# Mixture-of-experts kernel on one core: 31 expert tiles of 256 rows and 9 of 128 in place of 39 of 256

## Chip, core and metric

The kernel runs on 1 core of one Trainium2 chip. The metric is the device time of one execution in microseconds, and for a comparison the median of several executions of each kernel on the same chip.

## What is computed

The input is x, 4 sequences of 1024 tokens, 256 numbers each (4096 token rows). First a linear attention with 16 heads, causal over buckets of 64 tokens, then a layer norm of its sum with x. Then a mixture of experts and a second layer norm:

```python
logits = xf @ router_w.T + router_b
routing = softmax(logits)
sel_w, sel_idx = top_k(routing, 2)
sel_w = sel_w / sel_w.sum(axis=-1, keepdims=True)
shared_out = _ffn(xf, shared_w1, shared_b1, shared_w2, shared_b2)
for w1, b1, w2, b2, we in experts:            # 8 experts
    acc += we[:, None] * _ffn(xf, w1, b1, w2, b2)
x = layernorm(xf + shared_out + acc)
```

Here `_ffn` is gelu(x @ w1.T + b1) @ w2.T + b2 with 1024 hidden units. Each token goes to 2 of the 8 experts, so that the experts see 8192 rows in all, in lists whose lengths are known only when the kernel runs.

## The kernel before, in words

**Precision.** Each factor of the large products is split into a high and a low bf16 half; a product is three matmuls (high x high, high x low, low x high).

**Stage A (0 to 203 us)** walks over 32 blocks of 128 tokens. It computes attention and the first layer norm, stores the normalised rows twice in DRAM (as bf16 halves for the second stage, `token_rows_split`; as float32 with the shared bias added, `residual_rows`), loads the weights of all nine networks chunk by chunk into SBUF and splits them. In each step SyncE also issues one transfer that writes zeros into `slot_rows_split`, and two in seven of the last eight steps: 39 in all. Each list of an expert is later stored there in places that are multiples of 256 rows, and what no token fills must be zero. There are 39 x 256 = 9984 slots (line 40).

**Stage B** is a loop over tiles of 256 rows, 55 in the whole: 11 tiles of token rows through the shared network (`HEAD`), 39 tiles of slots through their expert (`SLOT_TILES`), and the last 5 shared tiles, among which the final layer norm of the first 11 is done. In a tile:

- TensorE, first layer (line 603): for each of 8 blocks of 128 hidden units 6 matmuls, weights loaded, 256 token columns moving. Then the second layer (line 622): for each block 3 products, each for 2 halves of 128 rows; here the hidden rows are loaded and 256 columns of weights move. 48 matmuls and 48 weight loads in each layer.
- For slots, TensorE's sequencer reads the tile's expert number (line 591) and works out the address of each weight block by register operations. These are rows `PEldq FUSED_REGOPS` in the trace; `ISA` in the excerpts of the order below. They are run by the sequencer that also issues the matmuls.
- ScalarE: a GELU for each block out of PSUM (line 723), and for each pair of blocks the high half by a copy to bf16 (line 711). VectorE: the low half by a subtraction (line 949, `low`). The second layer waits at each pair for its low half (`s_lo`), and the GELU of a pair waits for the low half two pairs back, which frees its buffer.
- VectorE then adds the bias or the residual row (lines 967, 977) and for slots multiplies with the gate (line 981). For slots GpSimd has taken token number and gate from two columns of the slot row (`extract`, lines 1107, 1109) and adds the rows into `residual_rows` by an indirect DMA for each half (line 1121). It waits for the adds of the tile before ahead of the next extraction.
- SyncE loads by a transposing DMA the tile two ahead once its buffer is free (`load_XT`, line 372), then the two columns, then the expert's bias row.

**The router's arithmetic** is on VectorE (lines 870 to 943), where every operation waits for the one before. It lies between the pieces of the first shared tiles: `ranks` and `count` behind the second and third low half of tile 0, `place` (the slot of each token, line 920 on) behind its fourth, and `experts` (the expert of each tile, line 938 on) behind the fourth low half of tile 1. `place` releases GpSimd, which scatters the 8192 rows to their slots by 64 indirect DMAs while the shared tiles run. All of these must have landed before the first slot tile is loaded. The tables that `count` and `experts` compare with are columns of `const` (C_THR, C_J).

```python
tile(0, 0, None, {1: (ranks,), 2: (count,), 3: (place,)})
tile(1, 1, None, {3: (experts,)})
```

## Time and profile before

| | |
|---|---|
| median of 3 runs | 807.51 us (807.48 to 809.8) |
| profiled execution, its time | 807.86 us |
| its span, first to last instruction | 805.7 us |
| TensorE matmul record busy | 775.2 us, 96% |
| ScalarE, VectorE, GpSimd busy | 473.1, 378.2, 414.5 us |
| chain that ended last | TensorE 89%, VectorE 4% |
| granted TensorE clock, mean | 0.990 |

The page of the profile divides the span in 40 slices. TensorE is at 9 tenths or more in nearly all of them; the queues of DMA are at 7 to 9 tenths up to 315 us and at 4 tenths from there. The record of a matmul has a modelled end, so a full record is no proof of a full array; starts are measured, and the distance between them is what the text counts with.

### The profile page before, as it was taken

The numbers are of one execution on the slowest core, as the hardware profiler recorded it, in microseconds if no ns is written. First come the engines' busy times: TensorE is split into PE (matmuls) and PEld (weight loads), VectorE is DVE, ScalarE is ACT, GpSimd is POOL, SyncE is SP. The second block draws the span as 40 slices with busy tenths as digits, with TensorE's granted clock in tenths as the row PEclk, the third lists the DMA queues.
The fourth block names the chain that finished last, engine by engine and source line by source line (L and its number), as shares of the span: only waits on it lengthen the run. The fifth ranks groups of instructions, "written<-read, shape, count | busy, mean of one in ns | idle before, by whom it ended". The sixth has DMA issues, their size and how long they took to land.

```text
span 805.7 us, 22979 instructions
## 1 busy us (share of the span) xinstructions
PE 775.2 (96%) x6628; PEld 650.6 (81%) x6629; DVE 378.2 (47%) x1012; ACT 473.1 (59%) x1033; POOL 414.5 (51%) x470
## 2 busy tenths in 40 slices
PE   5999999998799999999999999999999999999986
PEld 3777777776688888888888888888888888888875
DVE  4666666675743333343433433433343343333574
ACT  4788787886355555555555555555555555555564
POOL 2878787887077883133344433333334344433364
PEclk9999999999799999999999999999999999999998
DMA  7777787896389994234444444433444444343853
GB/s 234 232 246 248 229 245 242 263 278 182 106 248 253 272 262 123 58 59 63 65 65 65 65 57 56 63 59 61 64 65 65 65 65 56 57 62 51 234 118 119
DMA packets 141331, 109.20 MB, mean 136 GB/s; under 512 B 76016, under 2 KB 129776, under 8 KB 141296
## 3 DMA queue, kind: packets, MB, share of 16 engines
q1 hardware_dynamic: 126992, 90.08, 42.6%
q0 software_dynamic: 14304, 18.69, 14.3%
q8 instruction: 18, 0.29, 0.2%
q14 instruction: 17, 0.14, 0.1%
HBM read 49.60 MB, written 44.71 MB: 117 GB/s over the span
## 4 chain that ended last, share of the span: by engine, by line
PE 89%; DVE 4%; issue 2%; POOL 2%; ACT 1%; DMA 1%; SPq 0%; DVEq 0%; POOLq 0%; ACTq 0%
PE bank L603 34%; PE bank L622 33%; PE bank L516 8%; PE bank L507 5%; PE bank L576 3%; PE bank L566 2%; PE bank L547 1%; DVE region L993 1%; DVE region L949 1%; PE bank L527 1%; PE bank L536 1%; PE bank L542 1%; DMA const<-in_const 1%; POOL region L1139 1%; ACT region L711 1%
## 5 line engine op out<-in xcount | busy, mean ns | idle before, releaser
L723 ACT ACTIVATE region<-bank,b 128x256 f32<-128x256 f32 x440 | 206.6, 470 | 266.4 <-PE bank L603 222.0
L603 PE MATMUL bank<-region,weights 128*128 128x256 bf16 x2640 | 300.7, 274 | 1.8 <-DVE logits L786 0.3
L622 PE MATMUL bank<-weights,region 128*128 (+1 forms) x2640 | 299.4, 273 | 3.1 <-DVE region L949 3.0
L603 PEld LDWEIGHTS bank<-region,weights 128*128 (+1 forms) x2640 | 256.5, 98 | 39.6 <-issue 6.4
L622 PEld LDWEIGHTS bank<-weights,region 128*128 128x128 bf16 x2640 | 255.3, 98 | 38.3 <-DVE region L949 5.6
L949 DVE TENSOR_TENSOR region<-region 128x512 bf16<-128x512 f32 x220 | 152.9, 695 | 231.4 <-ACT region L711 231.3
L1121 POOL DMA_INDIRECT residual_rows<-region,row_slot x78 | 124.5, 1596 | 158.5 <-DVE region L981 142.5
L711 ACT ACTIVATE region<-region 128x512 bf16<-128x512 f32 x220 | 136.9, 622 | 1.7
L1107 POOL TENSOR_SCALAR row_slot<-mark,const 128x1 int32<-128x1 f32 x78 | 30.3, 395 | 117.3 <-DMA residual_rows<-region,row_slot 103.6
L516 PE MATMUL bank<-region 128*128 128x512 bf16 (+1 forms) x384 | 69.5, 332 | 7.8 <-DMA const<-in_const 7.8
L1053 POOL TENSOR_TENSOR weights<-region,weights 128x1152 f32 (+1 forms) x32 | 75.9, 2373 | 0.0
L1093 POOL DMA_INDIRECT slot_rows_split<-region,slot_i x64 | 66.3, 1035 | 18.1 <-issue 14.9
L977 DVE TENSOR_TENSOR region<-bank,region 128x256 f32<-128x256 f32 x78 | 29.5, 420 | 83.7 <-PE bank L622 83.7
L516 PEld LDWEIGHTS bank<-region 128*128 128x128 bf16 x384 | 38.2, 105 | 25.9 <-DMA const<-in_const 7.5
L507 PE MATMUL bank<-region 128*128 128x136 f32 x256 | 45.7, 301 | 2.0 <-ACT region L688 1.4
L507 PEld LDWEIGHTS bank<-region 128*128 128x128 f32 x256 | 34.0, 189 | 16.4 <-issue 8.6
L694 ACT ACTIVATE weights<-region 128x1152 f32 (+1 forms) x32 | 37.3, 1164 | 2.2 <-DMA region<-in_ffn 2.1
L576 PE MATMUL bank<-region 128*128 128x256 f32 x128 | 33.0, 380 | 0.6 <-ACT region L662 0.6
L668 ACT ACTIVATE region<-region 128x256 f32<-128x256 f32 x32 | 13.3, 417 | 33.2 <-DVE region L780 33.2
L1059 POOL TENSOR_TENSOR region<-region,const 128x1 f32<-128x1 f32 x32 | 17.6, 549 | 27.9 <-DVE region L774 27.9
L1048 POOL TENSOR_TENSOR region<-region 128x256 bf16<-128x256 f32 x32 | 21.4, 670 | 16.0 <-ACT region L644 14.3
L758 DVE TENSOR_TENSOR region<-bank,const 128x272 f32<-128x272 f32 x60 | 26.5, 441 | 4.8 <-PE bank L507 3.7
(103 smaller groups left out, 569.9 us busy)
## 6 DMA issues: line engine op xcount, KB each, us to landing
region<-in_ffn SPq DMA_DIRECT2D x32, 576.0 KB, 4.8
slot_rows_split<-zero SPq DMA_DIRECT2D x39, 258.0 KB, 4.6
region<-token_rows_split SPq DMA_DIRECT2D x16, 512.0 KB, 6.5
region<-residual_rows SPq DMA_DIRECT2D x27, 256.0 KB, 6.9
region<-in_b SPq DMA_DIRECT2D x39, 128.0 KB, 3.2
region<-in_xT SPq DMA_DIRECT2D x16, 256.0 KB, 4.4
region<-in_x SPq DMA_DIRECT2D x32, 128.0 KB, 4.6
token_rows_split<-region SPq DMA_DIRECT2D x32, 128.0 KB, 4.3
```

The lines of the kernel that those rows point to most:

```text
L507: mm = pe.matmul(ctx_ps[:, g, :], ek[k % 2][r][:, g * P:(g + 1) * P], vx[k % 2][:, g, :], start=(k == 0 and r == 0 and g == 0), stop=(k == ...
L516: mm = pe.matmul(out, xs[k % 2][:, xp * KC + c, :], wqkv[wp][:, c, lo:hi], start=(n == 0 and c == 0), stop=(n == len(terms) - 1 and c == K ...
L576: mm = pe.matmul(WO[:, 0:D], attnT[k % 2][:, g * P:(g + 1) * P], wout[:, g, :], start=(g == 0), stop=(g == KC - 1))
L603: mm = pe.matmul(H[f % 4][:, 0:TILE], weights(part * ALL_W + c * FF + f * P, P), XT[p][:, xpart * KC + c, :], start=(m == 0 and c == 0), s ...
L622: mm = pe.matmul(Y[h][:, 0:D], src[:, f, h * P:(h + 1) * P], w2, start=(f == 0 and part == 0 and src is hh), stop=(f == FC - 1 and src is hl))
L694: act.activation(w_part(t, 0), stage[k % 2], ACT.Copy).then_inc(s_wh, 1)
L711: act.activation(hh[:, 2 * g:2 * g + 2].rearrange("p f n -> p (f n)"), hf[g % 2], ACT.Copy)\
L723: act.activation(hf[f // 2 % 2][:, f % 2 * TILE:(f % 2 + 1) * TILE], H[f % 4][:, 0:TILE], ACT.Gelu_apprx_tanh, bias=bias).then_inc(s_g, 1)
L949: dve.tensor_tensor(hl[:, 2 * g:2 * g + 2].rearrange("p f n -> p (f n)"), hf[g % 2], hh[:, 2 * g:2 * g + 2].rearrange("p f n -> p (f n)"), ...
L1053: pool.tensor_tensor(w_part(t, 1), stage[k % 2], w_part(t, 0), ALU.subtract).then_inc(s_wl, 1)
L1093: pool.indirect_dma_start(slot_d, bass.IndirectOffsetOnAxis(ap=slot_i[:, c, k:k + 1], axis=0), sc_f[q][:, t, :], None).then_inc(st_sc[q], 16)
L1121: pool.indirect_dma_start(res_d, bass.IndirectOffsetOnAxis(ap=idx_s[p][:, h:h + 1], axis=0), yo[p][:, h, :], None, compute_op=ALU.add).the ...
```

## The change

Slots are counted in positions of 128 rows. A list gets as many tiles of 256 as it fills beyond their first half, and where one more half is needed it lies in a tile of 128. So many positions suffice for any lists: (8192 + 8 x 127) / 128, 71. The kernel computes 31 full tiles (`FULL`) and then 9 single ones (`SINGLE`), 9088 slots. `tile`, `high`, `low`, `outputs`, `extract` and `add_rows` take the number of halves; each engine's loop over slots has 31 tiles in it and just outside, and a second loop of two single tiles a turn follows. A single tile's semaphores count as much as a full tile's. The zeros are written by 32 transfers of 573 columns a partition in place of 39 of 516.

```diff
@@ -40,12 +40,17 @@
-SLOT_TILES = TOP * N_TOK // TILE + EXPERTS - 1
-SLOTS = SLOT_TILES * TILE
+POSITIONS = (TOP * N_TOK + EXPERTS * (P - 1)) // P
+SINGLE = EXPERTS + 1
+FULL = (POSITIONS - SINGLE) // 2
+SLOT_TILES = FULL + SINGLE
+SLOTS = POSITIONS * P
...
+ZERO = -(-POSITIONS * ROW // 2 // TILES)
...
@@ -301,10 +309,20 @@
-            with loop(eng, HEAD + 2, TAIL - 1, 2) as i0:
+            with loop(eng, HEAD + 2, HEAD + FULL - 1, 2) as i0:
                 for j in range(2):
                     tile(i0 + j, (HEAD + j) % 2, i0 + (j - HEAD))
-            tile(TAIL - 1, (TAIL - 1) % 2, SLOT_TILES - 1)
+            tile(HEAD + FULL - 1, (HEAD + FULL - 1) % 2, FULL - 1)
+            tile(HEAD + FULL, (HEAD + FULL) % 2, FULL, 1)
+            with loop(eng, HEAD + FULL + 1, TAIL, 2) as i0:
+                for j in range(2):
+                    tile(i0 + j, (HEAD + FULL + 1 + j) % 2, i0 + (j - HEAD), 1)
...
@@ -348,9 +366,10 @@
-                    sp.dma_start(one(zero_v, t), zero[:]).then_inc(st_zero, 16)
-                    if isinstance(t, int) and TILES - BT <= t < SLOT_TILES - BT:
-                        sp.dma_start(zero_v[t + BT], zero[:]).then_inc(st_zero, 16)
...
+                    sp.dma_start(part, zero[:, 0:width]).then_inc(st_zero, 16)
...
@@ -600,8 +634,8 @@
-                            mm = pe.matmul(H[f % 4][:, 0:TILE], weights(part * ALL_W + c * FF + f * P, P),
-                                           XT[p][:, xpart * KC + c, :],
+                            mm = pe.matmul(H[f % 4][:, 0:halves * P], weights(part * ALL_W + c * FF + f * P, P),
+                                           XT[p][:, xpart * KC + c, 0:halves * P],
...
@@ -618,7 +652,7 @@
-                        for h in range(2):
+                        for h in range(halves):
                             mm = pe.matmul(Y[h][:, 0:D], src[:, f, h * P:(h + 1) * P], w2,
...
@@ -1095,39 +1165,46 @@
+            def add_rows(n, p, then_halves=2, halves=2):
...
-                for h in range(2):
-                    wait(pool, s_yo, 2 * n + (2 * HEAD + h + 1))
+                for h in range(halves):
+                    wait(pool, s_yo, 2 * n + (2 * HEAD + (h + 1) * (2 // halves)))
```

In VectorE's `count`, `place` and `experts` the arithmetic of the two kinds of tile is added. `place` before and now:

```diff
-                then(dve.tensor_tensor(et(excl), et(excl), base_e.unsqueeze(2).to_broadcast([P, EXPERTS, TILES]),
-                                       ALU.add))
...
+                then(dve.tensor_tensor(te(upto), te(tmp), each(from_e), ALU.is_ge))
+                then(dve.tensor_tensor(te(upto), te(upto), each(jump_e), ALU.mult))
+                then(dve.tensor_tensor(te(tmp), te(tmp), each(base_e), ALU.add))
+                then(dve.tensor_tensor(tmp, tmp, upto, ALU.add))
```

TensorE, from the end of a full tile's second layer into the next tile's first layer, in the kernel before (L591 reads the expert's number, L603 is the first layer, L622 the second, `ISA` a register operation, 128x256 the size of the result; the number ahead of x is that of equal rows in a line):

```order
L622 MATMUL bank<-weights,region 128x256 x4
L256 REGISTER_ALU
L256 COMPARE_AND_BRANCH
L591 TENSOR_LOAD expert_i
L591 ISA x2
L603 ISA
L603 MATMUL bank<-region,weights 128x256
L603 ISA
L603 MATMUL bank<-region,weights 128x256 x3
L603 ISA
```

And in the changed kernel, from the last full tile into the first single one, where the lines are 625, 637 and 656:

```order
L656 ISA
L656 MATMUL bank<-weights,region 128x256 x4
L625 TENSOR_LOAD expert_i
L625 ISA x2
L637 ISA
L637 MATMUL bank<-region,weights 128x128
L637 ISA
L637 MATMUL bank<-region,weights 128x128 x3
L637 ISA
```

The first layer keeps each of its rows, with 128 columns in place of 256. The second layer of a single tile, on to the loop behind it:

```order
L656 ISA
L656 MATMUL bank<-weights,region 128x256
L656 ISA
L656 MATMUL bank<-weights,region 128x256 x2
L264 UNCONDITIONAL_BRANCH
L264 ISA
L625 TENSOR_LOAD expert_i
L625 ISA x2
L252 ISA x2
L637 ISA
```

It has one or two matmuls behind each register operation where a full tile has two or four.

VectorE, from tile 0's fourth low half (L949) to the slots as whole numbers (L930), in the kernel before:

```order
L949 TENSOR_TENSOR region<-region 128x512
L920 SCALAR_TENSOR_TENSOR small<-const,small 128x8
L921 TENSOR_TENSOR small<-small 128x8
L922 TENSOR_SCALAR small<-small 128x8
L923 TENSOR_TENSOR region<-region,small 128x256
L926 TENSOR_TENSOR region<-region 128x256
L928 TENSOR_TENSOR region<-region 128x256
L929 TENSOR_REDUCE slot_f<-region 128x32
```

The same place in the changed kernel, up to the operation that stood at L926 (now L971) and the four behind it:

```order
L960 TENSOR_SCALAR small<-small 128x8
L961 TENSOR_SCALAR small<-small 128x8
L962 SCALAR_TENSOR_TENSOR small<-small 128x8
L963 TENSOR_SCALAR small<-small 128x8
L964 TENSOR_TENSOR small<-small 128x8
L965 TENSOR_SCALAR small<-small 128x8
L971 TENSOR_TENSOR region<-region 128x256
L972 TENSOR_TENSOR region<-region,small 128x256
L973 TENSOR_TENSOR region<-region,small 128x256
L974 TENSOR_TENSOR region<-region,small 128x256
L975 TENSOR_TENSOR region<-region 128x256
```

Nine operations of 8 elements (three more stand at L957 to L959) are there in place of three; one of 256 elements is gone ahead of L971, and four are new behind it.

## Rows read from the trace of the kernel before

**Rows 1.** Busy time by stretch, 326.43 to 740.57 us.

```profile
core 0: us, PE busy (x) PEld busy (x) DVE busy (x) ACT busy (x) POOL busy (x), PEclk, DMA share, GB/s
326.43:740.57 414.14, 412.38 (x3747) 361.11 (x3745) 157.47 (x310) 220.14 (x468) 155.17 (x187) 1.00 0.41 62
```

**Rows 2.** The chain of waits, from 300 us: start, length, what.

```profile
300.39 5.24 PE bank L622 x48
```

**Rows 3.** Waits of the weight loads, 330 to 720 us: total, times, longest.

```profile
PEld bank L603 <- issue: 6.4, 18, 0.4
```

**Rows 4.** Line 603, 506.5 to 517.3 us: ns min/median/max, first and last start.

```profile
L603 PE MATMUL bank<-region,weights x48: 272/273/273, 507.2 to 512.3; 128*128 128x256 bf16 x48
L603 PEldq FUSED_REGOPS  x32: 46/46/46, 506.9 to 511.4; - x32
```

**Rows 5.** Lines 622 (501.0 and 506.5 us on) and 603 (517.2 us on).

```profile
L622 PEldq FUSED_REGOPS  x16: 46/46/46, 501.4 to 505.8; - x16
...
L622 PEldq FUSED_REGOPS  x16: 46/46/46, 511.7 to 516.3; - x16
...
L603 PEldq FUSED_REGOPS  x32: 46/46/46, 517.8 to 522.3; - x32
```

**Rows 6.** Groups of instructions with shapes apart: busy, mean ns | idle before.

```profile
L723 ACT ACTIVATE region<-bank,b 128x256 f32<-128x256 f32 x440 | 206.6, 470 | 266.4 <-PE bank L603 222.0 <-DVE region L949 40.1
L711 ACT ACTIVATE region<-region 128x512 bf16<-128x512 f32 x220 | 136.9, 622 | 1.7
L644 ACT ACTIVATE region<-region 128x256 bf16<-128x256 f32 x32 | 13.7, 428 | 4.1 <-DMA region<-in_xT 4.1
L949 DVE TENSOR_TENSOR region<-region 128x512 bf16<-128x512 f32 x220 | 152.9, 695 | 231.4 <-ACT region L711 231.3
```

**Rows 7.** Timeline of GpSimd: start, length, what [idle before].

```profile
509.40 1.62 POOL L1121 DMA_INDIRECT residual_rows<-region,row_slot  x1 [3.01 <-DVE region L981]
...
515.99 0.56 POOL L1107 TENSOR_SCALAR row_slot<-mark,const 128x1 int32<-128x1 f32 x2 [3.10 <-DMA residual_rows<-region,row_slot]
```

**Rows 8.** Timeline of VectorE, 218 to 236 us.

```profile
218.38 0.29 DVE L916 TENSOR_REDUCE small<-region 128x8 f32<-128x128 f32 x1
218.71 0.69 DVE L949 TENSOR_TENSOR region<-region 128x512 bf16<-128x512 f32 x1
219.31 0.17 DVE L920 TENSOR_TENSOR_SCAN small<-const,small 128x8 f32<-128x8 f32 x1
...
221.05 0.42 DVE L928 TENSOR_TENSOR region<-region 128x256 f32<-128x256 f32 x1
...
222.99 0.75 DVE L967 TENSOR_TENSOR region<-bank,region 128x256 f32<-128x256 f32 x2
224.82 0.69 DVE L949 TENSOR_TENSOR region<-region 128x512 bf16<-128x512 f32 x1 [1.08 <-ACT region L711]
...
228.44 0.74 DVE L949 TENSOR_TENSOR region<-region 128x512 bf16<-128x512 f32 x1 [1.12 <-ACT region L711]
...
235.30 0.69 DVE L949 TENSOR_TENSOR region<-region 128x512 bf16<-128x512 f32 x1 [2.23 <-ACT region L711]
```

**Rows 9.** Timeline of TensorE: tile 1's second layer.

```profile
226.87 5.40 PE L622 MATMUL bank<-weights,region 128*128 128x256 bf16 x48
```

**Rows 10.** Timeline of SyncE's queue: the first slot load.

```profile
312.47 1.23 SPq L372 DMA_TRANSPOSE region<-slot_rows_split  x1
```

**Rows 11.** Busy time by stretch in stage A, columns as in rows 1.

```profile
140.00:180.00 40.00, 39.83 (x293) 29.40 (x292) 27.14 (x98) 32.64 (x77) 33.84 (x35) 1.00 0.90 272
```

**Rows 12.** Waits from 740 us on.

```profile
DVE region L967 <- DMA region<-residual_rows: 2.5, 1, 2.5
```

**Rows 13.** Busy time by stretch around a fall of the clock; line 603 from 213.3 us.

```profile
209.00:213.00 4.00, 1.21 (x7) 0.99 (x8) 3.73 (x11) 0.00 (x0) 0.00 (x0) 1.00 0.83 244
213.00:216.00 3.00, 3.00 (x17) 2.18 (x15) 1.61 (x4) 2.11 (x5) 0.00 (x0) 0.51 0.11 40
...
L603 PE MATMUL bank<-region,weights x15: 413/421/422, 213.1 to 216.1; 128*128 128x256 bf16 x15
```

More of the change, by code:

```diff
@@ L584, in _, with tile @@
             steps_A(pe, step)
-            def tile(i, p, n, ranks=False):
+            def tile(i, p, n, halves=2, ranks=False):
                 if n is None:
@@ L703, in _, with high @@
             act.activation(r_tmp[1], r_tmp[0], ACT.Exp).then_inc(s_rexp, 1)
-            def high(i, g):
+            def high(i, g, halves):
                 wait(act, s_g, 8 * i + 2 * g + 2)
@@ L903, in ranks @@
                 dve.tensor_copy(tmp, PRE[:, 0:n_te]).then_inc(s_ranked, 1)
-            n_e, end_e, base_e = col[5][:, 0:EXPERTS], col[6][:, 0:EXPERTS], col[7][:, 0:EXPERTS]
+            n_e, odd_e, end_e, base_e, from_e, jump_e, last_e = (
+                small[:, (5 + i) * TILES:(5 + i) * TILES + EXPERTS] for i in range(7))
             def count():
@@ L933, in experts @@
             def experts():
-                for lo in range(0, SLOT_TILES, TILES):
-                    n = min(TILES, SLOT_TILES - lo)
-                    a = te(small[:, 8 * TILES:8 * TILES + n_te])[:, 0:n, :]
+                whole = single_m[:, 0:WHOLE]
+                for lo in range(0, WHOLE, TILES // 2):
+                    n = min(TILES // 2, WHOLE - lo)
+                    a = te(small[:, 12 * TILES:12 * TILES + n_te // 2])[:, 0:n, :]
                     then(dve.tensor_tensor(a, end_e.unsqueeze(1).to_broadcast([P, n, EXPERTS]),
@@ new lines, in experts, with each @@
+                own, number, any_, pair_ = (single_f[:, i * SINGLE:(i + 1) * SINGLE] for i in range(4))
+                m = single_m[:, SINGLE * EXPERTS:2 * SINGLE * EXPERTS].rearrange("p (q e) -> p q e", e=EXPERTS)
+                def each(ap):
+                    return ap.unsqueeze(1).to_broadcast([P, SINGLE, EXPERTS])
+                then(dve.tensor_tensor(m, const[:, C_POS:C_POS + SINGLE].unsqueeze(2).to_broadcast([P, SINGLE, EXPERTS]),
+                                       each(last_e), ALU.is_equal))
@@ new lines, in experts @@
+                then(dve.tensor_tensor(m, m, each(odd_e), ALU.mult))
+                then(dve.tensor_reduce(any_, m, X, ALU.add))
+                then(dve.tensor_tensor(m, m, each(const[:, C_J:C_J + EXPERTS]), ALU.mult))
+                then(dve.tensor_reduce(number, m, X, ALU.add))
+                for k in range(2):
+                    n = (SINGLE + 1 - k) // 2
+                    then(dve.tensor_copy(own[:, k:SINGLE:2], whole[:, FULL:FULL + n]))
+                then(dve.tensor_scalar(any_, any_, -1.0, 1.0, ALU.mult, ALU.add))
@@ L943, in experts, with low @@
+                then(dve.tensor_tensor(own, own, any_, ALU.mult))
+                then(dve.tensor_tensor(expert_f[:, FULL:SLOT_TILES], own, number, ALU.add))
                 dve.tensor_copy(expert_i[:], expert_f[:]).then_inc(s_experts, 1)
-            def low(i, g):
+            def low(i, g, halves):
                 wait(dve, s_hh, 4 * i + g + 1)
-                dve.tensor_tensor(hl[:, 2 * g:2 * g + 2].rearrange("p f n -> p (f n)"), hf[g % 2],
-                                  hh[:, 2 * g:2 * g + 2].rearrange("p f n -> p (f n)"), ALU.subtract)\
-                    .then_inc(s_lo, 1)
@@ L1004, in shifts, with tile @@
                     .then_inc(s_shift2, 1)
-            def tile(i, p, n, between={}, own=None):
+            def tile(i, p, n, halves=2, between={}, own=None):
                 for g in range(4):
-                    low(i, g)
+                    low(i, g, halves)
                     for part in between.get(g, ()):
                         part()
-                outputs(i, p, n, own)
+                outputs(i, p, n, own, halves)
             def first(tile):
@@ L1020, in first @@
                 gates()
-                tile(0, 0, None, {1: (ranks,), 2: (count,), 3: (place,)})
-                tile(1, 1, None, {3: (experts,)})
+                tile(0, 0, None, between={1: (ranks,), 2: (count,), 3: (place,)})
+                tile(1, 1, None, between={3: (experts,)})
                 tile(2, 0, None)
```

169 lines of the change are left out of this document (107 added, 62 removed).

## The prediction

> **What bounds the kernel now.** Start with the engine totals and the stretch that the change rebuilds [rows 1]: from 326.4 us, where the first tile of expert rows starts, to 740.6 us, where the last has ended, TensorE's record is busy 412.4 of 414.1 us at a granted clock of 1.00, VectorE 157, ScalarE 220, GpSimd 155. The chain of waits has one layer behind the other, 48 matmuls in 5.24 us each, with nothing between [rows 2]. That is 0.109 us a matmul of 256 columns and 10.48 us a tile; 414.1 us over 39 tiles is 10.62.
>
> The missing 0.14 us is the first clue to what bounds a smaller tile. The waits of the weight loads [rows 3] hold 6.4 us in 18 pieces of "issue", one for each turn of the two-tile loop: there TensorE waits for its own sequencer. So look at the sequencer. In one first layer [rows 4] it runs 32 register operations (the weights of an expert lie at an address that is worked out for nearly each matmul), the first at 506.9, the last at 511.4: 31 steps in 4.5 us, 0.145 us each, waits' arithmetic included. The matmuls of this layer run 507.2 to 512.3, behind it. The sequencer needs 4.5 us for what the array needs 5.24 for; it is hidden by 0.7 us and no more.
>
> **The slots, term by term.** The 78 half tiles of now become 71: 31 tiles as before, and 9 of 128 rows. Rows alone would give 7 half tiles x 5.24 = 37 us. But the single tile keeps the instruction list of the first layer: 48 matmuls, 48 weight loads, 32 register operations, on 128 columns each. Only the second layer loses half of its matmuls, 48 to 24 of 256 columns, and none of its 16 register operations, as the excerpts of TensorE's order show. So I cost the single tile by both clocks.
>
> By the array: a matmul of 128 columns costs at most half of 0.109 us, plus a share that does not shrink: some 0.055; 48 x 0.055 + 24 x 0.109 = 5.3 us.
> By the sequencer: first layer 4.5 us; 0.3 to the second layer's first operation (511.4 to 511.7); 15 steps x 0.145 = 2.2; then the fixed part between tiles (loop branch, read of the expert's number, check): last operation 505.8, next tile's first 506.9, 1.1 us; over the loop's edge 516.3 to 517.8, 1.5 us [rows 5]; mean 1.3. Sum 4.5 + 0.3 + 2.2 + 1.3 = **8.3 us**.
> By the chain of ScalarE and VectorE, which turns the first layer into two bf16 halves: for a pair of blocks GELU, copy (the high half) and subtraction (the low half). They take 0.47, 0.62 and 0.70 us now [rows 6]. For half the columns: the copy 0.43 and the subtraction 0.42, from operations of 256 elements [rows 6, 8], and a GELU of 128 near 0.37 (the copy falls by 0.19 for 256 elements, so by 0.1 for 128). ScalarE: 2 x 0.37 + 0.43 = 1.17 us a pair, the sequencer 8 steps x 0.145 = 1.16. They are even; by the second layer the last low half is ready about 0.2 us before it is asked for. I take no wait, and +0.5 us a tile as the bad end.
> By GpSimd: a full tile's first scatter-add issues at 509.40 and the next extraction starts at 515.99, two issues later; with one issue fewer (1.62 us and the 0.3 before it) and one conversion of two, it is done about 6 us after the rows are ready [rows 7]. Covered by 8.3.
>
> The largest is the sequencer, so 8.3 us. From the first single's start to the next shared tile's (fixed addresses, no read): 8 x 8.3 + (4.8 + 24 x 0.109) = 66.4 + 7.4 = 73.8 us. The 31 full tiles take 31 x 10.62 = 329.2. Together 403.0 against 414.1: **-11.1 us**. Bounds: 7.1 us a tile if only ScalarE, VectorE and GpSimd bind (-22), 8.8 us if the low halves come late too (-6.6).
>
> The Trainium skill, "TensorE: Matmul & The Clock Gate", section "Back-to-back issue gap", puts a sustained load-and-multiply pair at N = 128 at about 81 ns. By it the first layer would take 3.9 us, a single tile about 6.5, and the sum would be near 782 us. The trace has no bf16 matmul of 128 columns; what it has is the sequencer's 4.5 us.
>
> **The router's arithmetic.** VectorE works out the places between its pieces of shared tiles 0 and 1, each small operation waiting for the one before. Prices are the operation and the 0.03 to 0.04 us to the next [rows 8]: 0.20 us for 8 elements (0.17 long), 0.32 for 128 (0.29), 0.46 for 256 (0.42). The count's comparison grows from 128 to 256 elements (+0.14) and gets a second sum (+0.32): +0.46 ahead of tile 0's last low half, which ends at 219.40; it is asked for 12 matmuls before the layer ends, and the layer ends a first layer ahead of 226.87 [rows 9]: 226.87 - 5.24 - 1.31 = 220.3. Hidden, by 0.4 us. The placing gains six operations of 8 elements (+1.2) and four of 256 (+1.84), and loses one (-0.49): +2.55. So tile 0's output, at 222.99, comes at 226.0, and tile 1's first low half ends at 227.35, not 225.51: 1.84 late. Tile 1's second layer starts at 226.87. ScalarE's fifth GELU reuses the buffer that this low half frees, so the whole chain shifts by 1.84: the third low half, 229.18, comes at 231.0, with 24 matmuls (2.6 us) behind it; the layer ends at 233.7 in place of 232.1. **+1.6 us.** Bounds: 0.6 (only the first low half is late) to 3.0 (all of the VectorE time on the path).
> The experts' numbers cost 19 operations for 6, 1.8 us to 4.5 us, starting at 231.9: done at 236.4. Tile 1's output follows them, then tile 2's first low half at 237.1, which would come at 235.30 + 1.6 = 236.9 anyway. Price 0.2 at most; the cover is the 2.2 us in which VectorE waits for ScalarE [rows 8].
> GpSimd's scatters start 3 us later. Their last store has let the first slot load go at 312.47 [rows 10]; that load is wanted at 326.4. Hidden, 10 us to spare; the same for SyncE's queue, where the wait for the places stands ahead of tile 3's load.
>
> **Zero rows, constants, loads.** 39 zeroing transfers of 258 KB become 32 of 287, so the busiest steps of the first stage lose one of two and the others grow by 11%. With two zeroings in many of its steps the stretch from 140 us has its 16 queues busy 0.90 and TensorE's record full [rows 11]; 29 KB more in a step with one is less than that. 0, bounds +-0.5. The slot loads of singles are issued two tiles ahead as before and are half the size. Zero.
> **Tail.** The last tile of the slots has one scatter-add, 1.9 us less before the residual rows are read. The first own tile waited for these rows [rows 12], but TensorE's second layer ended only 0.3 us before they came: -0.3, bounds -1.5 and 0.
>
> **Sum.** -11.1 + 1.6 + 0.1 + 0 - 0.3 = -9.7 from the profiled execution's 807.86 us, which is 0.35 above the median of 807.51: 798.2, and by the median 797.8. I say **798**.
>
> **Rivals.**
> *The array sets the pace.* If the sequencer's 0.145 us is a pace that it takes because its queue is full and it is not needed sooner, singles run faster. Against: the steps keep one distance whether one or three matmuls stand between two operations, and the 18 waits for issue [rows 3]. ScalarE's and VectorE's chain binds then: first low half 2.5 us into the tile, three more at 1.28, the last 12/2 matmuls: 7.1 us. Nine of them save 11 us more: 787. Chance 0.09.
> *The clock falls (the slower side).* The array streams 48 x 0.053 + 24 x 0.107 = 5.1 us of each 8.3. The lower clock (1.2 GHz of 2.4) was granted behind a stretch in which the record was busy 1.21 of 4.00 us [rows 13]. At it, 15 matmuls of 256 columns take 3.0 us, 0.214 each. A single is then 48 x 0.107 + 24 x 0.214 = 10.3 us, 2 us over the sequencer, and low halves and GELUs come later. Nine cost 18 us more: 816; slower than now once over half of their time is at that clock. For it: gaps behind each small matmul that no stage of now has for 70 us. Against: a matmul starts every 0.1 us, so the record stays busy throughout, and the first stage, which mixes matmuls of 8 to 512 columns, keeps 1.00 [rows 11]. Chance 0.06. The Trainium skill, the same page, section "HAM oscillation — how this bites in real kernels", tells of thin matmul kernels that fall back to half rate in their waits; what it describes is idle for a transfer, and the rows here show none.
> *The low halves come late.* ScalarE's fixed time is larger than I take, each group of the second layer waits, 8.8 us or more a tile, router +3: 803 to 806. Chance 0.12.
> *The edit does not act*: all 71 positions are computed whatever the lists hold, so the times do not depend on the data. Under 0.01.
>
> **The numbers.** The forecast's own case (794 to 802) has 0.72. The range takes in the late low halves and leaves out the two far rivals: 793 to 805. A measurement here can tell 0.3%, 2.4 us: faster 0.91, same 0.03, slower 0.06.
>
> **What would show it.** Right: TensorE from first single to first shared tile 74 us; register operations 32 and 16 a single, still 0.145 apart, matmuls starting in groups behind them; waits for "issue" at 603's counterpart in the tens of us; clock 1.00. Tile 1's second layer ending 1.6 us later. Wrong: singles near 7 us with no such waits (first rival); a clock of 0.5 in that stretch (second); the second layer of singles waiting for the subtraction (third).

## The result and the profile after

The changed kernel took **801.18 us** (median of 4 runs, 800.42 to 801.71) where the kernel before took 807.62 on the same chip: ratio 0.9907, 95% interval 0.9891 to 0.9923. That is faster, inside the range of 793 to 805, and 3.2 us above the forecast of 798. A second comparison of the same two kernels (an experiment below) gave 799.32 against 808.43: 0.9889, interval 0.9872 to 0.9906.

The profiled execution took 801.53 us, its span is 799.7 us. Cut at the first matmul of each tile, the two spans differ like this (us):

| stretch | before | after | difference | forecast |
|---|---|---|---|---|
| stage A, up to the first shared tile | 203.65 | 205.11 | +1.46 | 0 |
| shared tile 0 | 17.98 | 17.99 | 0 | 0 |
| shared tile 1 | 10.48 | 12.49 | +2.01 | +1.6 |
| shared tile 2 | 10.48 | 10.73 | +0.25 | +0.1 |
| shared tiles 3 to 10 | 83.84 | 83.84 | 0 | 0 |
| slots: 39 tiles, or 31 and 9 | 414.14 | 329.12 + 74.02 | -11.00 | -11.1 |
| own tiles 0 to 3 of the last five | 46.31 | 46.34 | 0 | 0 |
| last tile, to the end of the span | 18.84 | 20.06 | +1.22 | -0.3 |

The busy time by stretch, core 0 (stretch: its length, then the busy time of PE, PEld, DVE, ACT and POOL with their instructions, granted clock, share and rate of DMA), for the 31 full tiles and for the 9 single ones (both stretches are set 0.15 us behind the first matmul of their tiles):

```profile
330.31:659.44 329.13, 327.71 (x2980) 287.93 (x2978) 125.00 (x246) 175.22 (x372) 117.67 (x149) 1.00 0.41 61
659.44:733.46 74.02, 67.29 (x650) 49.51 (x648) 22.82 (x56) 35.49 (x108) 20.82 (x26) 1.00 0.33 52
```

TensorE's record, full to 412.4 of 414.1 us before [rows 1], now has 6.7 us of gaps in 74 us, though the record of a small matmul (219 ns, below) is far longer than the 96 ns from one start to the next. The clock stays at 1.00. In one single tile, the first layer's line and the second layer's from 708.5 us on:

```profile
L637 PEld LDWEIGHTS bank<-region,weights x48: 95/96/99, 709.2 to 713.7; 128*128 x48
L637 PE MATMUL bank<-region,weights x48: 219/223/228, 709.2 to 713.7; 128*128 128x128 bf16 x48
L637 PEldq FUSED_REGOPS  x32: 46/46/46, 709.1 to 713.6; - x32
```

```profile
L656 PEld LDWEIGHTS bank<-weights,region x24: 95/97/98, 714.0 to 716.4; 128*128 128x128 bf16 x24
L656 PEldq FUSED_REGOPS  x16: 46/46/46, 713.9 to 716.1; - x16
```

```profile
L637 PEldq FUSED_REGOPS  x32: 46/46/46, 717.6 to 722.1; - x32
```

32 register operations in 4.5 us, the last matmul 0.1 us behind the last of them; 0.3 us on to the second layer's first; 16 in 2.2 us; 1.5 us over the loop's edge. The full tile's 4.5 us [rows 4] have not shrunk by anything. The waits from 655 to 733 us name it (engine, line and what it waited for: total us, times, longest):

```profile
PEld bank L637 <- issue: 9.2, 16, 1.3
...
PE bank L637 <- issue: 5.8, 8, 1.0
PEld bank L656 <- issue: 2.3, 11, 0.2
```

9.2 us in 16 waits for "issue" at the first layer, in 78 us; before it was 6.4 in 18, in 390 us [rows 3]. In the chain of waits (start, length, what) TensorE no longer follows itself without a gap:

```profile
705.89 2.81 PE bank L656 x24
708.70 0.47 issue
709.17 1.82 PE bank L637 x18
711.26 0.13 issue
711.38 0.42 ACT region L745
711.82 0.44 DVE region L1019
```

A second layer of 24 matmuls, the sequencer's turn, 18 matmuls of the next, and then the chain goes through ScalarE's copy and VectorE's low half. Inside the first layer the two paths are nearly equal: ScalarE works 2 x 0.36 + 0.41 = 1.1 us on a pair of blocks, and the sequencer's 8 register operations take 8 x 0.145 = 1.2. Shapes apart, from 655 to 733 us (busy, mean ns | idle time before, by what ended it):

```profile
L757 ACT ACTIVATE region<-bank,b 128x128 f32<-128x128 f32 x72 | 26.2, 364 | 39.1 <-PE bank L637 33.1 <-DVE region L1019 5.7
L1019 DVE TENSOR_TENSOR region<-region 128x256 bf16<-128x256 f32 x36 | 15.3, 426 | 36.4 <-ACT region L745 36.4
L745 ACT ACTIVATE region<-region 128x256 bf16<-128x256 f32 x36 | 14.7, 409 | 0.3
```

GELU 0.364, low half 0.426, copy 0.409 us, where 0.37, 0.42 and 0.43 were taken.

Now tile 1. TensorE's timeline after (start, length, what, idle before):

```profile
223.10 5.40 PE L637 MATMUL bank<-region,weights 128*128 128x256 bf16 x48
229.36 1.47 PE L656 MATMUL bank<-weights,region 128*128 128x256 bf16 x12 [0.85 <-DVE region L1019]
231.08 1.48 PE L656 MATMUL bank<-weights,region 128*128 128x256 bf16 x12 [0.25 <-DVE region L1019]
232.96 2.79 PE L656 MATMUL bank<-weights,region 128*128 128x256 bf16 x24 [0.40 <-DVE region L1019]
235.59 5.40 PE L637 MATMUL bank<-region,weights 128*128 128x256 bf16 x48
```

And VectorE's: tile 0's last low half, the end of the placing, tile 0's output, tile 1's first low half:

```profile
221.00 0.69 DVE L1019 TENSOR_TENSOR region<-region 128x512 bf16<-128x512 f32 x1
...
227.30 0.42 DVE L978 TENSOR_REDUCE slot_f<-region 128x32 f32<-128x256 f32 x1
227.87 0.75 DVE L1036 TENSOR_TENSOR region<-bank,region 128x256 f32<-128x256 f32 x2
228.53 0.68 DVE L1019 TENSOR_TENSOR region<-region 128x512 bf16<-128x512 f32 x1
```

Counted from tile 1's start (221.63 before, 223.10 after), the output comes at +4.77 in place of +1.36, and the low half starts at +5.43 in place of +3.19 [rows 8]. Counted between starts, the three waits of the second layer are 1.02, 0.41 and 0.57 us (the first start against 223.10 + 5.24, the others against 12 x 0.109 after the one before), and that is the 2.0 us. The idle times in brackets are shorter, 1.50 in sum, since they begin at a matmul's modelled end.

The end of the span is where the forecast had the wrong sign. VectorE's output of the last tile:

```profile
791.74 0.76 DVE L1036 TENSOR_TENSOR region<-bank,region 128x256 f32<-128x256 f32 x2 [1.84 <-DMA out<-region]
```

It waits 1.84 us for the store of own tile 2, from whose buffer it is to write again. That store was issued 12.0 us before the end and landed after 4.0 us; before, it took 2.4. The queues from 787.6 to 792.0 us:

```profile
q1 hardware_dynamic: 591, 0.57, 39.6%
q8 instruction: 1, 0.02, 2.1%
...
out<-region SPq DMA_DIRECT2D x2, 256.0 KB, 3.1
```

One packet of queue 8, "instruction", is on the way with the store: 16 KB of some engine's program, 1.5 us long, beginning 0.4 us after the store's issue. The trace of the kernel before has none at that place; there an earlier store, issued 1.3 us before the last tile's start, has such a packet 1.4 us behind its issue and lands after 3.85 us, but nothing waits for it. The pad experiments below are on this packet.

### The profile page after: what moved, and what is told of

Same layout as the page of the kernel before. It is cut to its first block, busy times and chain, and to the rows that moved or that the text cites. A ratio compares the mean times of both kernels' runs of the same rounds, so it can differ in the third digit from the quotient of the medians.

```text
span 799.7 us, 22790 instructions
## 1 busy us (share of the span) xinstructions
PE 760.8 (95%) x6493; PEld 628.5 (79%) x6509; DVE 373.6 (47%) x1025; ACT 463.5 (58%) x1045; POOL 400.0 (50%) x457
## 4 chain that ended last, share of the span: by engine, by line
PE 83%; DVE 7%; issue 4%; ACT 2%; POOL 2%; DMA 1%; SPq 0%; ACTq 0%; DVEq 0%; POOLq 0%
PE bank L637 31%; PE bank L656 30%; PE bank L550 8%; PE bank L541 5%; PE bank L610 3%; PE bank L600 3%; DVE region L1019 2%; ACT region L745 1%; PE bank L581 1%; DVE region L1063 1%; PE bank L561 1%; PE bank L570 1%; PE bank L576 1%; DMA const<-in_const 1%; ACT region L757 1%
## 5 line engine op out<-in xcount | busy, mean ns | idle before, releaser
L757 ACT ACTIVATE region<-bank,b 128x256 f32<-128x256 f32 (+1 forms) x448 | 203.2, 454 | 266.3 <-PE bank L637 218.5
L637 PE MATMUL bank<-region,weights 128*128 128x256 bf16 (+1 forms) x2688 | 300.8, 267 | 7.4 <-issue 5.8
L637 PEld LDWEIGHTS bank<-region,weights 128*128 (+1 forms) x2688 | 251.4, 98 | 52.4 <-issue 14.2
L656 PE MATMUL bank<-weights,region 128*128 (+1 forms) x2472 | 282.0, 273 | 5.5 <-DVE region L1019 4.6
L656 PEld LDWEIGHTS bank<-weights,region 128*128 128x128 bf16 x2472 | 237.2, 98 | 41.4 <-DVE region L1019 7.2
L1019 DVE TENSOR_TENSOR region<-region 128x512 bf16<-128x512 f32 (+1 forms) x224 | 146.2, 653 | 230.7 <-ACT region L745 228.5
L1192 POOL DMA_INDIRECT residual_rows<-region,row_slot x71 | 113.8, 1603 | 154.2 <-DVE region L1051 140.4
L745 ACT ACTIVATE region<-region 128x512 bf16<-128x512 f32 (+1 forms) x224 | 131.7, 588 | 1.8
L1177 POOL TENSOR_SCALAR row_slot<-mark,const 128x1 int32<-128x1 f32 x71 | 23.0, 330 | 122.1 <-DMA residual_rows<-region,row_slot 104.7
L550 PE MATMUL bank<-region 128*128 128x256 bf16 (+1 forms) x369 | 69.4, 332 | 8.5 <-DMA const<-in_const 7.8
L1129 POOL TENSOR_TENSOR region<-region,const 128x1 f32<-128x1 f32 x32 | 17.6, 551 | 28.6 <-DVE region L808 28.4
```

Of the source, the lines that this page charges most:

```text
L550: mm = pe.matmul(out, xs[k % 2][:, xp * KC + c, :], wqkv[wp][:, c, lo:hi], start=(n == 0 and c == 0), stop=(n == len(terms) - 1 and c == K ...
L637: mm = pe.matmul(H[f % 4][:, 0:halves * P], weights(part * ALL_W + c * FF + f * P, P), XT[p][:, xpart * KC + c, 0:halves * P], start=(m == ...
L656: mm = pe.matmul(Y[h][:, 0:D], src[:, f, h * P:(h + 1) * P], w2, start=(f == 0 and part == 0 and src is hh), stop=(f == FC - 1 and src is hl))
L745: act.activation(hh[:, 2 * g:2 * g + 2, 0:halves * P], hf[g % 2][:, :, 0:halves * P], ACT.Copy)\
L757: act.activation(hf[f // 2 % 2][:, f % 2, 0:halves * P], H[f % 4][:, 0:halves * P], ACT.Gelu_apprx_tanh, bias=bias).then_inc(s_g, 1)
L1019: dve.tensor_tensor(hl[:, 2 * g:2 * g + 2, 0:halves * P], hf[g % 2][:, :, 0:halves * P], hh[:, 2 * g:2 * g + 2, 0:halves * P], ALU.subtrac ...
```

## The experiments

The theory: the sequencer's register operations set the pace of the single tiles; of the 3.2 us over the forecast, a part is the router's arithmetic, a part the late store. The rivals: the array or the chain of ScalarE and VectorE sets the pace; the router's surplus is something else in the rebuilt start; the late store comes from the new order of loads and scatter-adds.

**x1_wide.** First layer of single tiles on all 256 columns, as in full tiles:

```diff
-mm = pe.matmul(H[f % 4][:, 0:halves * P], weights(part * ALL_W + c * FF + f * P, P),
-               XT[p][:, xpart * KC + c, 0:halves * P],
+mm = pe.matmul(H[f % 4][:, 0:TILE], weights(part * ALL_W + c * FF + f * P, P),
+               XT[p][:, xpart * KC + c, :],
```

> The changed kernel, with the first layer of the nine single tiles on 256 columns again (TensorE alone; ScalarE reads 128 of them). Sequencer theory: a single tile stays at 8.1 to 8.6 us, because the array needs 5.24 us for a layer whose register operations take 4.65, and 5.24 + 2.62 is still under 8.3; total 0 to +2 us against the changed kernel's 801.2. Array theory: half of the columns had saved 48 x 0.05 us a tile, so it gives back up to 2.4 us a tile, +20 us.

803.29 us, ratio 0.9939 (0.9922 to 0.9955). The singles take 77.01 in place of 74.02 us: twice the columns in 432 matmuls cost 3.0 us, not 20. A little over the band of 0 to 2; one tile shows why:

```profile
L637 PE MATMUL bank<-region,weights x48: 272/273/281, 692.7 to 697.8; 128*128 128x256 bf16 x48
L637 PEldq FUSED_REGOPS  x32: 46/46/46, 692.6 to 697.1; - x32
```

```profile
L656 PEldq FUSED_REGOPS  x16: 46/46/46, 697.4 to 699.9; - x16
```

The first layer's register operations run as before, but the array is now behind them (697.8 against 697.1), and in the second layer the sequencer takes 2.5 in place of 2.2 us; that it is held by the matmuls it has already issued is the likely reading, not shown apart. These 0.3 us in nine tiles are most of the 3.0. The array is no cause of the 8.2 us.

**x2_fixed.** Single tiles take the shared network's weights, at fixed addresses: no read of the expert's number, no register operations. The kernel so leaves out that each list needs its own expert, and its output is wrong.

```diff
-                if n is None:
+                fixed = n is None or halves == 1
+                if fixed:
                     base = EXPERTS * EW
...
-                    return W[:, base + o:base + o + width] if n is None else W[:, bass.ds(base + o, width)]
+                    return W[:, base + o:base + o + width] if fixed else W[:, bass.ds(base + o, width)]
```

> The changed kernel, with the single tiles' weights at the fixed address of the shared network on TensorE: no register operations, no read of the expert's number by its sequencer. The single tiles so compute the wrong expert. Sequencer theory: the next bound shows, the chain of GELU, copy and subtraction: 7.1 us a tile in place of 8.3, near 790 us in all. Array theory (5.3 us a tile already near what the array and the other engines allow at 8.3): no change, 801.

782.76 us, 0.9696 (0.968 to 0.9712). A single tile takes 6.38 us, 48 matmuls of the first layer 2.7 us from start to start:

```profile
682.49 2.84 PE L638 MATMUL bank<-region,weights 128*128 128x128 bf16 x48
685.17 0.82 PE L657 MATMUL bank<-weights,region 128*128 128x256 bf16 x6
686.25 0.83 PE L657 MATMUL bank<-weights,region 128*128 128x256 bf16 x6 [0.25 <-DVE region L1020]
687.51 1.53 PE L657 MATMUL bank<-weights,region 128*128 128x256 bf16 x12 [0.43 <-DVE region L1020]
688.88 2.84 PE L638 MATMUL bank<-region,weights 128*128 128x128 bf16 x48
```

The second layer waits for low halves, so here the chain of ScalarE and VectorE binds, as the first rival supposed, but at 6.4 and not 7.1 us. VectorE's last two low halves of this tile:

```profile
687.02 0.43 DVE L1020 TENSOR_TENSOR region<-region 128x256 bf16<-128x256 f32 x1 [0.84 <-ACT region L746]
687.73 0.43 DVE L1020 TENSOR_TENSOR region<-region 128x256 bf16<-128x256 f32 x1 [0.28 <-ACT region L746]
```

The first low half ends 2.44 us into the tile (684.50 + 0.43 against 682.49), as the estimate had it (2.5), and the next two follow at 1.26 us each (1.28). But the fourth follows at 0.71: both GELUs of its pair are done before the third low half ends, and the copy alone is left. That is what the 7.1 us had too much. Of a single tile's 8.2 us the sequencer's work beyond the chain is 1.8. The Trainium skill, "TensorE: Matmul & The Clock Gate", section "Back-to-back issue gap", has about 81 ns for a pair at N = 128; the trace does not agree on either side, with 2.68 / 48 = 56 ns here, where nothing holds the array, and 4.6 / 48 = 96 ns where the register operations do.

**x3_one_address.** The middle dose: single tiles read the expert's number, but their first layer uses one address for all six matmuls of a block, so that 8 register operations are left of 32. What the kernel leaves out is that the six need different weights.

```diff
-weights(part * ALL_W + c * FF + f * P, P)
+weights(part * ALL_W + c * FF + f * P if halves == 2 else f * P, P)
```

> The changed kernel, with one weight address for the six matmuls of a block in the first layer of single tiles (the three products and two halves of the contraction use one weight block, so it is left out that they differ): 8 register operations there in place of 32, the read of the expert's number and the second layer as they are. Sequencer theory with 0.124 us for each register operation: 3.0 us less a tile for the sequencer, so the ScalarE and VectorE chain binds at 7.1 to 7.3 us: 791 to 793 us. If the read of the expert's number and the loop's branch were what costs, it stays near 801.

791.59 us, 0.9803 (0.9784 to 0.9822), in the expected band. The singles take 66.7 us, 7.4 each, and the first layer, with the same number of matmuls and weight loads, runs like that of the fixed addresses:

```profile
L637 PE MATMUL bank<-region,weights x48: 219/219/227, 695.3 to 698.0; 128*128 128x128 bf16 x48
L637 PEldq FUSED_REGOPS  x8: 46/46/46, 695.2 to 697.6; - x8
```

From the changed kernel to this one only register operations went: matmuls, weight loads and the read are the same in number. The first layer falls from 4.83 us, from its first matmul to the second layer's, to 2.72. That the register operations set its pace is so shown, and with x2_fixed, where the six addresses differ and are fixed, it is not the loading of different weights. But the tile gives back only 0.8 of these 2.1 us, since the low halves now hold its second layer:

```profile
698.03 0.84 PE L656 MATMUL bank<-weights,region 128*128 x6
699.16 0.84 PE L656 MATMUL bank<-weights,region 128*128 x6 [0.28 <-DVE region L1019]
700.42 1.55 PE L656 MATMUL bank<-weights,region 128*128 x12 [0.42 <-DVE region L1019]
702.60 1.57 PE L637 MATMUL bank<-region,weights 128*128 128x128 bf16 x25 [0.64 <-issue]
```

From the tile's start to the last group of its second layer it takes 5.11 us here (695.31 to 700.42) and 5.02 in x2_fixed (682.49 to 687.51): the same chain. The last line shows what x2_fixed has not, the wait between the tiles for the sequencer, which reads the expert's number and branches. So a single tile's 8.2 us are 6.4 of the chain, 1.0 for what lies between the tiles, and 0.8 for the 24 register operations of the first layer beyond the chain. The 7.4 us are not a pace of the 24 register operations that are left.

**r1_router.** The kernel before with junk operations on VectorE, as many and as large as the change adds to the counting, the placing and the experts' numbers; the results go nowhere.

```diff
...
+                for _ in range(6):
+                    then(dve.tensor_tensor(junk[:, 0:EXPERTS], base_e, end_e, ALU.add))
+                for _ in range(3):
+                    then(dve.tensor_tensor(junk[:], excl, upto, ALU.add))
                 dve.wait_ge(s_ranked, 1)
...
+                for _ in range(13):
+                    then(dve.tensor_tensor(junk[:, 0:EXPERTS], base_e, end_e, ALU.add))
                 dve.tensor_copy(expert_i[:], expert_f[:]).then_inc(s_experts, 1)
```

> The kernel before, with operations added to VectorE's routing that write to a spare tile, as long as those of the change: 0.5 us in the count, 6 of 8 elements and 3 of 256 in the placing (2.6 us), 13 of 8 elements in the experts' numbers (2.6 us). Theory: they lie on TensorE's path through the low halves of tile 1 and 2; +1.6 to +2.3 us against the kernel before, all of it in tiles 1 and 2. Rival: the loss sits elsewhere in the change (zeroing, constants), and this kernel takes 807.5 to 808.

811.03 us, 1.0037 (1.002 to 1.0053). Tile 1 takes 12.51 us, as in the changed kernel (12.49), tile 2 10.48. So the 2.0 us of tile 1 are VectorE's added time and nothing else of the change. Tile 2's 0.25 did not come with 13 small operations; in the changed kernel the experts' numbers are 19 operations, several of 72 to 128 elements. That those explain it was not tried apart.

**a1_again.** The changed kernel once more, five rounds.

> The changed kernel once more. Theory: of the 3 us between forecast and measurement, 0.5 is router arithmetic and the rest is spread of the first stage (203.2 to 205.1 us to the first shared tile in five traces of the same code) and of the last store; so this run's trace has the same 403.1 us for the slots and 12.5 and 10.7 for tiles 1 and 2, while the first stage may be anywhere in 203.2 to 205.2; the median lies at 799 to 801. Rival: the zeroing or the larger table of constants slows the first stage: it is at 204.6 to 205.2 again.

799.32 us, 0.9889. All stretches agree with the first profile within 0.15 us but two: stage A takes 203.95 us, not 205.11, and tile 0 17.42, not 17.99. Over the ten traces of kernels whose TensorE program starts alike, stage A lasts 203.0 to 206.0 us, with neither kernel on one side. The spread stands ahead of TensorE's 51st matmul, which starts at 25.6 to 28.6 us; from there to the first shared tile all ten take 177.4 to 177.7 us (177.5 in the kernel before and in both profiles of the changed one). So the +1.46 us of the first profile are this spread, and the zeroing has no cost that shows.

**r2_split.** The placing's last operations are moved behind tile 1's low halves, in three parts, and SyncE's load of tile 3 ahead of its wait for the places.

```diff
...
-tile(1, 1, None, between={3: (experts,)})
+tile(1, 1, None, between={0: (place_b,), 1: (place_c,), 2: (place_d,), 3: (experts,)})
```

> The changed kernel, with the last six operations of the placing moved from tile 0 to the gaps behind tile 1's first three low halves, and SyncE's load of tile 3 ahead of its wait for the places. Theory: tile 1's first low half is no longer late; tile 1 takes 10.5 to 10.9 us in place of 12.5; -1.6 to -2.0 us against the changed kernel. Rival: the later start of GpSimd's scatters (some 3 us) or of the loads is paid for in tiles 3 to 11, which took 83.84 us.

799.95 us, 0.9885 (0.9866 to 0.9903). Tile 1 is back at 10.48 us, tile 2 takes 10.86:

```profile
223.81 5.40 PE L639 MATMUL bank<-region,weights 128*128 128x256 bf16 x48
229.05 5.40 PE L658 MATMUL bank<-weights,region 128*128 128x256 bf16 x48
234.29 5.40 PE L639 MATMUL bank<-region,weights 128*128 128x256 bf16 x48
```

1.9 us gained on the two tiles, and the first slot tile is not later. The median does not show it against a1_again (799.95 and 799.32); the profiled execution's stage A was 205.82 us, 1.9 longer than there, which is as much as was gained. That too stands ahead of the 51st matmul, where the edit changes nothing.

**u1_by_four.** TensorE's two loops over slots take four tiles a turn, half as many edges.

```diff
+            u = 4 if eng.engine == mybir.EngineType.PE else 2
-            with loop(eng, HEAD + 2, HEAD + FULL - 1, 2) as i0:
-                for j in range(2):
+            with loop(eng, HEAD + 2, HEAD + FULL - 1, u) as i0:
+                for j in range(u):
...
```

> The changed kernel, with TensorE's loops over slots by four tiles a turn: 7 and 2 edges in place of 14 and 4. Sequencer theory: an edge costs a full tile 0.28 us (10.62 against 10.48) and a single tile 0.44 (8.55 against 8.11): 31 full tiles 327.1 in place of 329.1, singles 73.1 in place of 74.0; -2.9 us in all. Rival: more code makes the sequencer wait for its instructions, and nothing is gained.

796.82 us, 0.986 (0.9839 to 0.9881). The full tiles take 327.08 us, 2.0 less, the singles 73.19, 0.8 less. The last tile took 18.84 us, 1.2 less, which was not expected of it: no fetch lay on the store. That led to the four runs with pads.

**b1_both.** Both edits together.

> The changed kernel with both edits, placing split and TensorE's loops by four. The gains lie in different stretches and add up: -4.5 to -4.9 us against the changed kernel, 1.4% to 1.6% under the kernel before.

**795.69 us**, 0.9829 (0.9811 to 0.9848): tiles 1 and 2 together 21.3 us, slots 400.24, last tile 18.86. The gains in the stretches add up as expected: 1.9 us in tiles 1 and 2 and 2.9 in the slots. The last tile gives 1.2 more, which was not expected, and stage A was long again (205.99 us). Against a1_again's median the total is 3.6 us less, against the first one of the changed kernel 5.5. It has the lowest median of the kernels that leave no part of the work out; its interval and that of u1_by_four overlap.

**p1_pad64, p2_pad128.** The changed kernel with satisfied waits at the start of TensorE's program (two conditions to an instruction, so 128 and 256 lines for 64 and 128 instructions). It runs no other code; all that comes later in the program lies elsewhere in the 16 KB pieces.

```diff
-            pe.wait_ge(s_const, 16)
+            for _ in range(128 + 1):
+                pe.wait_ge(s_const, 16)
             pe.wait_ge(s_init, 1)
             steps_A(pe, step)
```

> The changed kernel with 64 more instructions (satisfied waits) at the start of TensorE's program and nothing else. Computes the same. Theory (a 16 KB piece of TensorE's program is fetched while the store of own tile 2 is landing, delays it from 2.4 to 4 us, and so the last tile): the piece is needed 64 instructions earlier, about 4 us in the tail, so it moves from 11.6 us before the end to about 15.6 and off the store (issued 12.0 before the end). The store lands 2.4 us after its issue, the last tile's output is not held by it, the last tile takes 18.85 us in place of 20.06. Rival (the late landing belongs to the order of loads and scatter-adds of the changed kernel, or to another engine's program): the fetch stays where it is, or the last tile stays near 20. The slots stay 403.1 in both. The extra waits themselves cost up to 4 us at the start, hidden or not.

> As the run with 64, with 128 more instructions. Theory: the fetch lies about 8 us earlier than in the changed kernel, at 19 to 20 us before the end, the last tile takes 18.85 us. Rival: near 20.

The last tile takes 18.84 and 18.85 us. The last fetch begins 5.6 and 0.2 us after the last tile's start, where it was 8.5 in the changed kernel, so the packets are TensorE's program. 64 instructions moved it by 2.8 us, not the 4 that were expected, and 128 by 8.3. With 64 instructions, the queues from 791.3 to 795.7 us, over the same store, and VectorE's output:

```profile
q1 hardware_dynamic: 544, 0.52, 35.8%
...
out<-region SPq DMA_DIRECT2D x2, 256.0 KB, 2.3
```

```profile
795.46 0.76 DVE L1037 TENSOR_TENSOR region<-bank,region 128x256 f32<-128x256 f32 x2 [0.64 <-PE bank L657]
```

The slots stay at 403.2 and 402.7 us. The kernels as a whole are slower than the changed one, 805.31 us (0.9972, 0.9957 to 0.9988) and 811.97 (1.0049, 1.0034 to 1.0064), since stage A takes 210.1 and 217.3 us: the added waits follow each other at 0.11 us (63 rows from 7.7 to 14.4 us, 127 from 7.6 to 21.2), and nothing covers them. "Hidden or not" was answered by not, and the cost was 5 to 6 us and not up to 4.

**p3_four_pad, p4_four_pad80.** The other direction: turns of four, with 148 and then 80 instructions ahead, to bring a fetch onto the store in a kernel that has none there. The edit is the same with 296 and 160 lines.

> The kernel with TensorE's loops over slots in turns of four, whose last tile took 18.84 us with a fetch at 18.8 us before the end, with 148 more instructions at the start of TensorE's program. Theory: its fetches in the tail come 9 us earlier (at about 28 before the end) and the next one now lies near 11 us before the end, on the store of own tile 2, as in the changed kernel: store landing near 4 us, last tile 19.9 to 20.4 us. Rival (turns of four cure the tail in another way): 18.85 as before. Slots 400.3 in both.

> As the run with turns of four and 148 instructions ahead, with 80 in place of 148. With 148 the last fetch began 5.15 us after the last tile's start and was over before the store of own tile 2 was issued, near 8.0 us after it; by the shifts between the runs with 64 and 148 instructions, 68 fewer put it about 3 us later, at 7.5 to 9 us, on the store's landing. Theory (the fetch delays the store and the store delays the last tile): the store lands about 4 us after its issue, VectorE's output of the last tile waits 1.7 to 1.9 us for a DMA, the last tile takes 19.9 to 20.4 us. Rival (turns of four cure the tail in another way, or the fetch is harmless there): 18.85 us again, no such wait. Slots 400.3 in both.

With 148 the aim was missed: the last fetch began 5.1 us after the last tile's start and was over before the store's issue at 8.0, and the last tile took 18.85 us. So that run did not test what it was to test; it shows only that a fetch 2.9 us ahead of the issue is harmless, as the one 2.4 us ahead in p1_pad64 was. With 80 the fetch began 8.6 us after the last tile's start, and the last tile took 20.35 us. VectorE's output, and the queues from 794.0 to 798.6 us:

```profile
798.28 0.76 DVE L1038 TENSOR_TENSOR region<-bank,region 128x256 f32<-128x256 f32 x2 [2.13 <-DMA out<-region]
```

```profile
q8 instruction: 1, 0.02, 2.1%
...
out<-region SPq DMA_DIRECT2D x2, 256.0 KB, 3.3
```

Over all fourteen traces: in five a fetch begins 0.4 to 1.3 us after the store's issue, and there the last tile takes 19.9 to 20.4 us; in nine it lies elsewhere, and there it takes 18.84 to 18.86. Turns of four cure nothing by themselves; the place of the fetch decides. Taken off the store in one kernel and put onto it in another, it moves the last tile by -1.2 and +1.5 us. The two medians are 812.08 us (1.0045, 1.0031 to 1.0058) and 806.26 (0.9973, 0.9958 to 0.9987), with stage A at 219.2 and 214.2 us.

## Why the prediction was right, and where it was not

- **The sequencer's 8.3 us a single tile.** Shown. 74.02 us where 73.8 were forecast, slots 403.14 where 403.0; the mechanism by register operations removed (x2, x3) and by columns added (x1). The first rival had the right second bound (the chain), at 6.4 us and not 7.1. Its terms as written, 2.5 + 3 x 1.28 + 0.65, give 7.0; the mis-sized one is the step to the fourth low half, 0.71 us and not 1.28. The sign "waits for issue in the tens of us" came smaller: 9.2 us for the weight loads and 5.8 for the matmuls, as a record of 219 ns covers the steps of 96 ns inside the layer and only the gaps between tiles show.
- **The router, +1.6 in tile 1 and 0.1 in tile 2.** Right in mechanism, too small: +2.01 and +0.25. The term mis-sized is tile 1's first low half, taken as 1.84 us late and measured 2.24 late. Tile 0's output came 3.4 us later against tile 1's start, not the 3.0 that the added operations make. The 0.4 stood already ahead of them: tile 0's third low half starts 4.98 us before tile 1 in both profiles of the changed kernel, 5.03 in r1_router, and 5.36 in the profiled execution of the kernel before. As r1_router has the old code up to there, this is no part of the change; and r2_split, with the changed kernel's code up to there, has 5.48. It is a spread between executions (4.95 to 5.48 us over the fourteen traces), and what makes it stays open. I built the sum on times of one execution in a stretch where its clock had just fallen [rows 13].
- **Scatters, slot loads, zeroing: nothing.** Held. Tiles 3 to 10 take 83.84 us in both, the slots begin right behind them, and stage A's difference stands ahead of its 51st matmul; from there both kernels take 177.5 us.
- **The tail, -0.3.** The step that failed: +1.22 us. Its own part, residual rows earlier, gave nothing: the rows' load was issued 6.7 us into the last stage (740.01 against 733.30), not 8.2, VectorE's wait of 2.5 us for it [rows 12] is gone, and own tiles 0 to 3 stayed at 46.3 us. What took its place is one 16 KB fetch of TensorE's program on top of a store that VectorE waits for. No row of the trace of before could have placed it, but its cost had rows: the packets of queue 8 were there to be seen, one of them with the store that lands after 3.85 us, and a term "code elsewhere, 0 to +1.5 us" would have been honest.
- **The clock.** 1.00 through the singles, so the second rival, 816 us, did not come; the record was busy 67.3 of 74.0 us. The section "HAM oscillation — how this bites in real kernels" of the same page of the Trainium skill tells of thin matmuls that fall to half rate in their waits for a transfer; the singles had waits for the sequencer alone, and no run here shows its case.
- **The low halves come late.** They bind for short stretches (ScalarE waits 5.7 us for them from 655 to 733 us) but the tile's 8.2 us is that of the sequencer; the third rival did not come.
- **The sum.** Measured terms: -11.0 + 2.3 + 1.2 = -7.5 us, where -9.7 was forecast. From 807.86 that gives 800.4, between the two medians of 801.18 and 799.32. The rest, 1 us either way, is no more than the spread at stage A's start.

## To carry to other kernels

When a tile is halved, count per engine which instructions halve: here the array's work did, the sequencer's 32 address operations of the first layer and 16 of the second did not, and 7 half tiles less gave 11 us, not 37. Before shrinking a tile, look at how far the sequencer's rows run ahead of the matmuls; in that layer the lead (0.7 us of 5.2 here) is all there is to gain until addresses are made cheaper, and making them fewer or fixed was worth more (7 and 16 us of the slots here, with wrong weights) than any other edit. When the operations are taken away, look for the next bound before counting the gain: here 2.1 us less in a layer gave 0.8 a tile. At this program's end a store lands after 2.4 us and its buffer is wanted again 2.9 us after its issue: with so little slack an edit elsewhere that moves the code fetches can take or give 1.2 us with no cause in the work itself.

## What was not expected of the hardware

- A 16 KB instruction fetch of TensorE lengthened a 256 KB store's landing from 2.4 to about 4 us (3.9 to 4.3) where it began 0.4 to 1.3 us after the store's issue; those that began 2.4 and 2.9 us ahead of the issue did nothing.
- 64 satisfied waits at the head of TensorE's program, 0.11 us apart, put the end of stage A 5 to 6 us later, 128 of them 12 to 13.
- With 256 columns in the first layer the register operations kept their 4.5 us, and only the 16 of the second layer, behind a fuller array, went from 2.2 to 2.5.
- The start of the program spreads: stage A took 203.0 to 206.0 us in ten profiled executions, all of it ahead of TensorE's 51st matmul, and that is more than the 2.0 us that an edit elsewhere gained.
